# Stationary operands of three matmul groups moved by 32 bytes in SBUF

**Profile.** One profiled execution on the slowest core, in us unless ns is written; L12 is line 12 of the kernel. 1 busy time (PEld: TensorE's weight loads), 2 busy tenths in 40 slices (PEclk: granted clock), 3 DMA queues, 4 the chain that ended last, 5 costly groups with the idle time before them and its releaser, 6 DMA issues.

```text
span 2147.6 us, 51982 instructions
## 1 busy us (share of the span) xinstructions
PE 2111.7 (98%) x22347; PEld 1820.9 (85%) x22347; DVE 1041.1 (48%) x2124; ACT 1053.9 (49%) x1859; POOL 261.0 (12%) x278
## 2 busy tenths in 40 slices
PE   8999999999999999999999999999999999999999
PEld 6766788888888888888888888888888888888988
DVE  6997444444444444444444343434343434455563
ACT  5776554444444444444544444444444444445654
POOL 4452220000000000001231000000000000011110
PEclk9999999999999999999999999999999999999999
DMA  5422122222222222223422222212121212223432
GB/s 170 140 68 79 19 50 50 50 50 51 50 51 51 51 51 51 51 50 110 122 73 50 50 50 51 51 42 59 41 60 43 57 42 53 58 70 94 136 99 69
DMA packets 447695, 140.16 MB, mean 65 GB/s; under 512 B 383052, under 2 KB 432618, under 8 KB 447466
## 3 DMA queue, kind: packets, MB, share of 16 engines
q1 hardware_dynamic: 447466, 136.83, 25.7%
HBM read 73.83 MB, written 29.36 MB: 48 GB/s over the span
## 4 chain that ended last, share of the span: by engine, by line
PE 94%; DVE 3%; ACT 1%; issue 1%; DMA 1%; SPq 0%; POOL 0%; POOLq 0%; ACTq 0%
PE ps_pr L1060 53%; PE ps_o L1179 17%; PE ps_c L1163 7%; PE ps_l L1148 6%; PE ps_o L1222 4%; PE ps_l L1032 2%; PE ps_o L1052 1%; PE ps_c L1042 1%; DVE z_p L755 1%; DVE g_lo L855 1%; PE ps_pr L1110 1%; DVE z_nmx L747 1%; PE ps_pr L1021 0%; PE ps_pr L1017 0%; PE ps_pr L1024 0%
## 5 line engine op out<-in xcount | busy, mean ns | idle before, releaser
L916 DVE TENSOR_REDUCE small<-ps_l 128x8 f32<-128x520 f32 x128 | 89.4, 699 | 641.6 <-PE ps_l L1148 641.6
L681 ACT ACTIVATE cx_hi<-ps_c 128x512 fp32r<-128x512 f32 x254 | 150.7, 593 | 482.2 <-PE ps_c L1163 482.2
L1179 PE MATMUL ps_o<-w_hi_o,cx_hi 128*128 128x256 f32 x1016 | 288.9, 284 | 0.0
L1179 PE MATMUL ps_o<-w_lo_o,cx_hi 128*128 128x256 f32 x1016 | 287.4, 283 | 0.0
L1179 PE MATMUL ps_o<-w_hi_o,cx_lo 128*128 128x256 f32 x1016 | 287.1, 283 | 0.0
L617 ACT ACTIVATE k_sb<-ps_pr,prm 128x512 f32<-128x512 f32 x256 | 176.3, 689 | 172.9 <-PE ps_pr L1060 172.9
L1060 PE MATMUL ps_pr<-h_hi,w_hi_q 128*128 128x512 f32 x640 | 257.6, 402 | 2.2 <-ACT g_raw L636 2.2
L1060 PE MATMUL ps_pr<-h_lo,w_hi_q 128*128 128x512 f32 x640 | 250.4, 391 | 0.0
L1060 PE MATMUL ps_pr<-h_hi,w_lo_q 128*128 128x512 f32 x640 | 249.5, 390 | 0.0
L613 ACT ACTIVATE q_sb<-ps_pr,prm 128x512 f32<-128x512 f32 x256 | 176.7, 690 | 136.6 <-PE ps_pr L1060 136.6
L621 ACT ACTIVATE v_sb<-ps_pr 128x512 f32<-128x512 f32 x256 | 153.1, 598 | 142.7 <-PE ps_pr L1060 142.7
(11 more groups left out here) (155 smaller groups left out, 3692.7 us busy)
## 6 DMA issues: line engine op xcount, KB each, us to landing
pt_sb<-s_sb SPq DMA_DIRECT2D x1024, 32.0 KB, 2.0
x_st<-x_scratch SPq DMA_DIRECT2D x41, 512.0 KB, 3.8
x_turned<-x_st SPq DMA_DIRECT2D x68, 128.0 KB, 2.9
x_t<-x_turned SPq DMA_DIRECT2D x17, 512.0 KB, 3.8
ct_st<-ctx_t SPq DMA_DIRECT2D x16, 512.0 KB, 4.0
x_scratch<-x_st SPq DMA_DIRECT2D x16, 512.0 KB, 3.0
w_raw_q<-weights SPq DMA_DIRECT2D x12, 512.0 KB, 4.8
z_x<-x SPq DMA_DIRECT2D x32, 128.0 KB, 2.2
```

The costliest lines, as they stand in the source:

```text
L681: e.activation(by_batch(context(U)[0], b), ps_c[b][:].rearrange("p (s q) -> p s q", q=Q), ACT.Copy).then_inc(S.cxhi_done, 1)
L916: e.reduce_max(four(mx), logits, AX.X).then_inc(S.max_done, 1)
L1179: ins = e.matmul(ps_o[ph][:, D * i:D * i + D], a[:, i, P * hh:P * hh + P], b[:, hg, D * hh:D * hh + D], start=(hg == 0 and i == 0 and hh = ...
```

**Timings so far.**

- median of 3 runs: 2148.32 us (2146.52 to 2149.39)
- profiled execution, its own time: 2149.39 us
- its span: 2147.6 us
- PE busy: 2111.7 us, 98%
- PEld (weight loads) busy: 1820.9 us, 85%
- DVE busy: 1041.1 us, 48%
- ACT busy: 1053.9 us, 49%
- POOL busy: 261.0 us, 12%
- chain that ended last: PE 94%; line 1060 (projections, MLP's first layer) 53%, line 1179 (output product) 17%, line 1222 (MLP's second layer) 4%

**Computes.**

```python
x = L0(x, ctx)            # x, ctx: (64, 64, 256), fp32
x = L1(x, ctx, ctx)

def L0(x_c, x_s):         # B = 64, channels 64, T 256; 1x1 convolutions W* are 64 x 64
    Mn, Mm = conv(Wn, bn, inorm(x_c)), conv(Wm, bm, inorm(x_s))
    A = softmax(einsum('bct,bcs->bts', Mn, Mm))
    Mo = einsum('bcs,bts->bct', conv(Wl, bl, x_s), A)
    return conv(Wo, bo, Mo) + x_c

def attention(q_in, kv_in, i):            # D = 256, H = 16 heads, K = 128
    q, k, v = (heads(a @ w + b) for ...)  # w: 256 x 2048
    k, v = append(k, bias_k), append(v, bias_v)      # 64 + 1 keys
    p = softmax(einsum('bqhk,bthk->bhqt', q, k) / sqrt(K))
    return einsum('bhqt,bthk->bqhk', p, v).reshape(b, q_len, H * K) @ wo + bo

def L1(x, xf_1, xf_2):
    for i, kv in ((1, xf_1), (2, xf_2)):
        x = x + attention(layer_norm(x), kv, i)
    h = gelu(layer_norm(x) @ w_fc1 + b_fc1) @ w_fc2 + b_fc2     # F = 1024
    return x + h
```

**Modification.** The small buffers are placed first. The K weights, and with them the MLP's inner layer that takes their place, and the context parts begin 32 bytes behind a multiple of 2048. So do the context parts of the last step. Some tiles change their order, and one tile of the first stage lies in a free part of the V weights. No instruction is added or left out.

```diff
--- before.py
+++ after.py
@@ -34,6 +34,8 @@
 EPS = 1e-5
 SCALE = float(K) ** -0.5
 ZPAIRS = BATCH // 2
+
+OFF = 32
 ZX, ZS = 8, 4
 ZAHEAD = 6
 ALL = LAYERS * BLOCKS
@@ -136,20 +138,34 @@
     base = (nc.sbuf_base + 63) // 64 * 64
     sp = Space(nc, base)
 
+    rows_sb, _ = sp.put("rows_sb", [P, K])
+    prm, _ = sp.put("prm", [P, 2, PRM])
+    small, _ = sp.put("small", [P, 3, 2 * HG])
+    mx, sm, rc = small[:, 0, :], small[:, 1, :], small[:, 2, :]
+    st6, _ = sp.put("st6", [P, PAIRS, 6])
+    mv, _ = sp.put("mv", [P, PAIRS, 2])
+    rstd, _ = sp.put("rstd", [P, PAIRS])
+    mhalf, _ = sp.put("mhalf", [P, PAIRS])
+
+
     w_hi, w_lo, w_raw, w_at = {}, {}, {}, {}
     PIECE = DC * HG * K
-    for n in "qkvo":
-        w_hi[n], w_at[n] = sp.put("w_hi_" + n, [P, GROUPS, PIECE], F32R)
-        w_lo[n], lo_at = sp.put("w_lo_" + n, [P, GROUPS, PIECE], F32R)
+    WEIGHT = GROUPS * PIECE * 4
+    sp.at = (sp.at + 2047) // 2048 * 2048
+    for n in "kqvo":
+        hi_at, lo_at = sp.at, sp.at + WEIGHT
+        if n == "k":
+            hi_at, lo_at = hi_at + OFF, lo_at + OFF
+        w_at[n] = hi_at
+        w_hi[n], _ = sp.put("w_hi_" + n, [P, GROUPS, PIECE], F32R, hi_at)
+        w_lo[n], _ = sp.put("w_lo_" + n, [P, GROUPS, PIECE], F32R, lo_at)
         w_raw[n], _ = sp.put("w_raw_" + n, [P, GROUPS, PIECE], F32, lo_at)
-    q_sb, shared_at = sp.put("q_sb", [P, 6, TOK])
-    k_sb, _ = sp.put("k_sb", [P, HG, 2 * PAIRS, KEYS])
-    v_sb, _ = sp.put("v_sb", [P, PAIRS, HG * K])
-    s_sb, _ = sp.put("s_sb", [P, 2 * HG, KEYS])
-
-    cx_hi, _ = sp.put("cx_hi", [P, 2, HG * P], F32R)
-    cx_lo, _ = sp.put("cx_lo", [P, 2, HG * P], F32R)
-    shared_end = sp.at
+        sp.at = lo_at + WEIGHT
+        if n == "k":
+            ident, _ = sp.put("ident", [P, P])
+            lmat, _ = sp.put("lmat", [P, H, H + 1])
+            pb_sb, _ = sp.put("pb_sb", [P, PAIRS, H + 1])
+            sp.at = (sp.at + 2047) // 2048 * 2048
     h_hi, _ = sp.put("h_hi", [P, DC, TOK], F32R)
     h_lo, h_at = sp.put("h_lo", [P, DC, TOK], F32R)
     h_raw, _ = sp.put("h_raw", [P, DC, TOK], F32, h_at)
@@ -161,20 +177,20 @@
     ct_st, _ = sp.put("ct_st", [P, DC, TOK], F32, kv_at)
 
     pt_sb, _ = sp.put("pt_sb", [P, 2 * HG, Q])
-    ident, _ = sp.put("ident", [P, P])
-    rows_sb, _ = sp.put("rows_sb", [P, K])
+    q_sb, shared_at = sp.put("q_sb", [P, 6, TOK])
+    v_sb, _ = sp.put("v_sb", [P, PAIRS, HG * K])
+
+    PART = 2 * HG * P * 4
+    cx_at = sp.at + OFF
+    cx_hi, _ = sp.put("cx_hi", [P, 2, HG * P], F32R, cx_at)
+    cx_lo, _ = sp.put("cx_lo", [P, 2, HG * P], F32R, cx_at + PART)
+    sp.at = cx_at + 2 * PART
+    k_sb, _ = sp.put("k_sb", [P, HG, 2 * PAIRS, KEYS])
+    s_sb, _ = sp.put("s_sb", [P, 2 * HG, KEYS])
     pbt_sb, _ = sp.put("pbt_sb", [P, TOK], F32R)
     bw_sb, _ = sp.put("bw_sb", [P, D], F32R)
     bw_f, _ = sp.put("bw_f", [H + 1, D])
-    lmat, _ = sp.put("lmat", [P, H, H + 1])
-    pb_sb, _ = sp.put("pb_sb", [P, PAIRS, H + 1])
-    prm, _ = sp.put("prm", [P, 2, PRM])
-    small, _ = sp.put("small", [P, 3, 2 * HG])
-    mx, sm, rc = small[:, 0, :], small[:, 1, :], small[:, 2, :]
-    st6, _ = sp.put("st6", [P, PAIRS, 6])
-    mv, _ = sp.put("mv", [P, PAIRS, 2])
-    rstd, _ = sp.put("rstd", [P, PAIRS])
-    mhalf, _ = sp.put("mhalf", [P, PAIRS])
+    shared_end = sp.at - 4096
     assert sp.at <= nc.sbuf_usable_end, (sp.at, nc.sbuf_usable_end)
 
     def parameter(which, layer):
@@ -184,7 +200,7 @@
         return prm[:, layer % 2, 5 * H + DC * which + c:5 * H + DC * which + c + 1]
 
     zs = Space(nc, shared_at)
-    z_w, _ = zs.put("z_w", [P, 4, P])
+    z_w, _ = zs.put("z_w", [P, 4, P], F32, w_at["v"] + 3 * PIECE * 4)
     z_wt, _ = zs.put("z_wt", [P, 4, P])
     z_xn, _ = zs.put("z_xn", [P, D])
     z_sn, _ = zs.put("z_sn", [P, D])
@@ -211,8 +227,8 @@
     g_raw, _ = sp.put("g_raw", [P, 4, TOK], F32, w_at["v"])
     b2_bc, _ = sp.put("b2_bc", [P, D], F32, w_at["v"] + 8192)
 
-    last_hi, _ = sp.put("last_hi", [P, 2, HG * P], F32R, w_at["v"] + 16384)
-    last_lo, _ = sp.put("last_lo", [P, 2, HG * P], F32R, w_at["v"] + 20480)
+    last_hi, _ = sp.put("last_hi", [P, 2, HG * P], F32R, w_at["v"] + 16384 + OFF)
+    last_lo, _ = sp.put("last_lo", [P, 2, HG * P], F32R, w_at["v"] + 20480 + OFF)
 
     def context(U):
         return (last_hi, last_lo) if U == LAST - 1 else (cx_hi, cx_lo)
```

**Predicted.** TensorE was taken as the bound in the long middle stretch. Of at most 71 us (5352 x 0.0133 us) half, 36 us, was taken off 2148 us, giving 2112 us, range 2072 to 2152 us.

**Outcome.** The kernel needs nearly the same time, 0.23% more.

| | before | after |
|---|---|---|
| median of 10 runs | 2147.6 us (2145.92 to 2151.86) | 2153.34 us (2150.5 to 2154.91) |
| profiled execution, its own time | 2149.39 us | 2150.5 us |
| its span | 2147.6 us | 2148.7 us |
| PE busy | 2111.7 us | 2115.1 us |

The ratio is 1.0023, 95% interval 1.0014 to 1.0032: the kernel became slower by 5.7 us, not faster by 36 us. The two profiled executions lie only 1.1 us apart.

A forecast was written before the change was run, and what follows sets the result against it.

The forecast's parts named there:

- TensorE is the bound and every ns of a start distance reaches the end: Long middle stretch: TensorE busy 1606 of 1610 us, so whatever one matmul gives back reaches the kernel's end.
- the 13.3 ns between the columns' own time and the start distance are partly a clash of two reads that begin at the same place: 5352 matmuls in K, output product and MLP's second layer: weight and moving reads disturb each other; shift removes at most 71 us.
- the output product gains: Output product: its 3048 matmuls were counted among the 5352 whose 0.0133 us extra the shift might partly remove.
- the Q and V projections keep their distances: Q and V projections: both operands keep their old residues, so they were left out of the 5352 affected matmuls.
- a weight read 32 bytes off takes longer by itself: Rival, 5352 shifted matmuls: a quarter more extra each, 0.0033 us, gives 18 us more, 2166 us; slower had chance 0.15.
- the moved small buffers add nothing: Moved small buffers and the first stage's weights: used too rarely to add anything.
- half of the prize: Estimate for the 5352 shifted matmuls: half of the at most 71 us, 36 us, as no row showed another residue.

**Why the prediction was wrong.**

The main cause of the outcome: the K projection became slower. Before, its weights and its moving operand, the context input, lay a multiple of 512 bytes apart. With 32 bytes more between them the matmuls, each loading its weights while the one before streams its 512 columns, start 233.1 ns apart and not 226.7. Over the 1449 such distances of the attention layers this makes 9.35 us, and the K weights and the MLP's inner layer shifted alone, with the context parts put back, took 2158.93 us against 2149.11 us before in the same series.

- **That TensorE is the bound and every ns of a start distance reaches the end: right.** The attention layers grew by 7.5 us, the sum of the changed start distances, and the medians by 5.7 us, while PE stayed busy for 1606 of the 1610 us of the middle stretch.
- **That the 13.3 ns between the columns' own time and the start distance are partly a clash of two reads that begin at the same place: wrong, and this is the step that failed.** For 512 columns the common place is the better one of those tried: with 32 or 64 bytes added the distance became 233.1 or 233.4 ns, so the extra grew from 13.3 to 20 ns. For 256 columns it did shrink, but in the output product from 13.0 to 11.7 ns (32 bytes) or 10.6 ns (64 bytes), not to half. The sum took one sign and one size for 5352 matmuls that fall into two kinds with opposite signs.
- **That the output product gains: right in direction, far off in size.** With the context parts shifted alone the kernel took 2146.36 us, a ratio of 0.9988 (0.9979 to 0.9998), so 2.8 us less than before, where half of 13.3 ns on 3048 matmuls would have been 20 us.
- **That the Q and V projections keep their distances: right for 32 bytes and for matmuls inside them.** The way from Q to the next group paid, since the next group's shifted weights are loaded under Q's last stream: 235.0 ns in place of 226.7, some 1 us in all.
- **That a weight read 32 bytes off takes longer by itself, the way named for a slower kernel (18 us more, 2166 us; slower had a chance of 0.15, and the range ended at 2152): wrong as a mechanism, right as a sign.** With every large tile moved by 32 bytes, K took 226.7 ns and the kernel 2146.37 us, a ratio of 0.9991 (0.9982 to 1.0). With the moving operands of Q and of the output product shifted and the stationary ones left, Q went from 227.6 to 233.2 ns. The difference of the two places counts, not the place of one.
- **That the moved small buffers add nothing: right.** The new layout with no shift took 2149.39 us, a ratio of 1.0001.

The loss in K and the gain in the output product were both shown alone. Of the two, 9.4 us and 2.8 us over the attention layers, there should remain 6.6 us; 7.5 us were found in the trace, 6.3 us with what the MLP's second layer gave, and 5.7 us between the medians (3.0 to 6.9 us by the interval). Waits that differ from one trace to the next move such sums by about 1 us: the Q group of the kernel with K alone had 1.4 us less of them.

The Trainium skill, in "TensorE: Matmul & The Clock Gate", section "Step-by-step: what each phase is for", says: "Loading the next tile's weights doesn't steal SBUF read bandwidth from the running matmul." The runs bear this out only in part: the load does run beside the stream, but where the two operands lie to each other moves the start distance, by +6.4 and +6.7 ns in K (512 columns) and by -1.3 to -4.1 ns in the output product and the MLP's second layer (256 columns). The measurement decides. The same page of the Trainium skill, section "Back-to-back issue gap", gives N / 2.4 + 2.5 ns for an isolated matmul, an estimate of 215.8 ns for 512 columns; the pairs of load and matmul within K took 226.7 ns at best.

What stays open is the mechanism below that. The runs do not say why 32 or 64 bytes more hurt under 512 columns and help under 256. Beside multiples of 512 bytes, which do no harm to K, no other differences were tried. For 32 bytes it was shown that the stream during the load decides: the shifted context parts loaded under a 512-column stream cost 8.3 ns more, and under 256-column streams 1.4 ns less, in one and the same kernel. For 64 bytes this does not hold of a single load: the first one under a 512-column stream took 225.8 ns, less than the 226.7 of before, and only those that follow were slow. So the columns of the stream are not the whole rule.

**What to carry to other kernels.**

In a stream of pairs of weight load and matmul, the two operands' start addresses to each other can be worth a few per cent of the start distance, and here the sign went with the columns of the matmul that streams during the load; so test each product alone and by its start distance before several are changed at once. Here a shift gave 1.1 to 3.4% of the distance in the groups of 256 columns and cost 3% in K's of 512. A constant extra per matmul in a trace is no proof that a change of address can remove it, and a mechanism without a row deserves no half of the prize in the sum.

**What the runs showed of the hardware that was not expected.**

- The slowed K matmuls do not all take the same: in the trace after the change they alternate between 235.0 and 231.7 ns, hi and lo parts and all slices alike, and in 63 sequences of 24 in the same way. With 64 bytes it is 235.8 and 230.9 ns. The three kinds of products follow each other with a period of three and the distances with one of two, so it is a pattern in time between the two streams, not a property of a slice.
- The pattern is carried on: K behind a shifted Q needed seven distances to come back from 233 to 226.7 ns, though K's own operands were not shifted. Even before the change V and Q behind the values' product show 236, 228, 232 and 231 ns behind a first distance of 337, and only then settle.
- The matmuls of the first stage went from half speed to full speed at different moments, between 12.3 and about 17.9 us, in the eight profiled kernels, and the two earliest reached the first Q projection about 3 us sooner. That is half of the 5.7 us between the medians.
